# Low half of k's projection: minus the identity on TensorE and a ScalarE copy, in place of a VectorE subtraction

## Chip, cores and metric

One core of a Trainium2 chip runs one program that holds a whole transformer layer. The metric is the device time of one execution in microseconds (us). The engines are TensorE (PE in the profile, its weight loads PEld), VectorE (DVE), ScalarE (ACT), GpSimd (POOL) and SyncE (SP), which issues most transfers.

## What is computed

The input is 32 sequences of 256 tokens of 128 channels. Differential attention with 16 heads of 8 channels comes first, then a layer norm, a mixture of 8 experts (two per token) beside a shared feed-forward net, and a second layer norm. The change touches only the projections k1 and k2:

```python
q1 = heads(q1_w, hs)
q2 = heads(q2_w, hs)
k1 = heads(k1_w, hs)
k2 = heads(k2_w, hs)
...
att1 = jnp.einsum('bhqd,bhkd->bhqk', q1, k1) * scale
att2 = jnp.einsum('bhqd,bhkd->bhqk', q2, k2) * scale
att1 = jax.nn.softmax(jnp.where(causal, att1, neg), axis=-1)
att2 = jax.nn.softmax(jnp.where(causal, att2, neg), axis=-1)
...
y = jnp.einsum('bhqk,bhkd->bhqd', att, v)
```

## The kernel before

The program has two parts. The attention takes the first 900 us or so, the feed-forward net the rest; only the attention is touched.

**Number format.** A float32 product is made from fp32r pieces. Each operand is split in a high part (a copy rounded to fp32r) and a low part (what the rounding left). The projections q and k of one sequence, both maps side by side, are 128 x 512 in PSUM: q in `y_bank`, k in `n_bank`. Their high parts are `part_hi[0]` and `part_hi[1]`, their low parts `part_lo[0]` and `part_lo[1]`. SyncE then spreads the parts over the rows of `q_stack` and `k_stack`, so that one matmul of depth 31 or 32 sums the products of high and low (`scores`).

**The low part of q** is already made in the way the change gives to k: `take_high` adds minus the identity times `part_hi[0]` to `y_bank` on TensorE (L959), and ScalarE copies what is left (`low_q`, L609). The low part of k is a VectorE subtraction from `n_bank` (`low_k`, L799).

**The loop.** Every engine has its own instruction stream, written by the same loop: `for i in range(B + 4)`, and inside `for s in range(12)`, the slots. The stream runs in the order in which it is written, and semaphores tie the engines together. In iteration i the work of several sequences lies side by side: sequence i has its scores for the row maxima, sequence i - 1 its scores for the exponentials, i + 1 its projections, i + 2 its turned input, i - 2 to i - 4 their ends. The scores of each slot hold both kinds: `scores(i, s)` on TensorE waits for the exponential of slot s - 1 (`exp_done`), since `exp_pair` is one buffer, and for the maxima of the slot before but for the last one (`max_done`).

Around the change the streams are, for iteration i:

- TensorE: slot 4, scores, projection of q of i + 1. Slot 5, scores, projection of k, `take_high` (q). Slot 6, scores, `turn_x(i + 2)` (L936), `turn_x1(i - 4)` (L1107). Slot 7, scores, `gate(i - 4)` (L1115), `shift(i, 0)` (L1036), `transpose_heads(i - 3)` (L1085). Slot 8, scores, `attend(i - 1, 0)`.
- ScalarE: slot 4, exponential (L648), high part of q (L605), small norms of i - 2 and i - 4. Slot 5, exponential, high part of k (L605), low part of q (L609), `copy_x1` (L670). Slot 6, exponential, `save_x1` (L675, writes `xrt`), `high_x` (L599, writes `xT_hi`). Slot 7, exponential, `save_shift`, `save_heads`.
- VectorE: slot 6, `low_k` (L799), two maxima (L815), `variance` (L838). Slot 7, `low_x` (L795, writes `xT_lo`, waits for `xT_hi`), two maxima.

Who waits for these: `gate` waits for `xrt`; `transpose_heads` waits for `xT_lo`, as both use `m_bank`; `shift(i, 0)` waits for the low part of k (`k_part_done`), since it writes `n_bank`; SyncE's `spread_low` waits for it too and sends it to `k_stack`, which `scores(i + 1, 0)` reads some ten us later. The steps of `save_x1` and `gate` exist from i = 4 on, that of `high_x` up to i = 29.

Of the kernel before, what the change touches and what calls it, by code (L numbers as in the profile page):

```python
# [37 lines left out]
ACT = mybir.ActivationFunctionType  # L38
# [196 lines left out]
def attention(nc, sb, sem, banks, ident, bias, route, t):  # L235
# [18 lines left out]
    minus_ident = sb("minus_ident", [P, P], F32R)  # L254
# [19 lines left out]
    part_hi = [sb(f"part_hi{i}", [P, 2 * T], F32R) for i in range(2)]  # L274
    part_lo = [sb(f"part_lo{i}", [P, 2 * T], F32R) for i in range(2)]
# [31 lines left out]
    y_bank, m_bank, n_bank = banks[3][:, 0, :], banks[3][:, 1, :], banks[1][:, 1, :]  # L307
# [19 lines left out]
    xT_saved = sem("xT_saved")  # L327
    part_ready = sem("part_ready")
    part_hi_done = sem("part_hi_done")
    part_left = sem("part_left")  # L330
    q_part_done = sem("q_part_done")
    k_part_done = sem("k_part_done")
    stack_in = [[sem(f"{a}_stack_in{i}") for i in range(4)] for a in "qk"]
# [52 lines left out]
    live = lambda n: 0 <= n < B  # L386
# [9 lines left out]
    with blk as block:  # L396
# [190 lines left out]
        def _(act):  # L587
# [16 lines left out]
                    act.wait_ge(stack_in[j][(n - 1) % 4], STACK_IN * ((n - 1) // 4 + 1))  # L604
                nc.scalar.activation(part_hi[j][:], (y_bank, n_bank)[j], ACT.Copy).then_inc(part_hi_done, 1)  # L605

            def low_q(n):
                act.wait_ge(part_left, n + 1)
                nc.scalar.activation(part_lo[0][:], y_bank, ACT.Copy).then_inc(q_part_done, 1)  # L609

            def save_v(n):
                act.wait_ge(v_ready, n + 1)
# [67 lines left out]
            high_part(0, 0)  # L680
            save_v(0)
            high_part(0, 1)
            low_q(0)
            high_x(1)
            for i in range(2, 4):
                fill_stack(i)
            for i in range(B + 4):
                for s in range(SLOTS):
                    if s == 0 and i == 1:
                        for k in range(4):  # L690
                            act.wait_ge(stack_set[k], 32)
                    if live(i - 1):
                        exponential(i - 1, s)
                    if s == 3 and i == 0:
                        act.wait_ge(setup_dve, LAMBDAS)
                        nc.scalar.activation(lam_sum[:], lam_sum[:], ACT.Exp).then_inc(lam_exp, 1)
                    if s == 0 and live(i - 2):
                        save_y(i - 2, 2)
                    if s == 1 and live(i - 1):
                        save_shift(i - 1, 1)  # L700
                    if s == 2 and live(i - 2):
                        save_y(i - 2, 3)
                    if s == 2 and live(i - 1):
                        send_shift(i - 1, 1)
                    if s == 3 and live(i + 1):
                        save_v(i + 1)
                    if s == 4 and live(i + 1):
                        high_part(i + 1, 0)
                    if s == 4 and live(i - 2):
                        square_den(i - 2)  # L710
                    if s == 5 and live(i + 1):
                        high_part(i + 1, 1)
                        low_q(i + 1)
                    if s == 4 and live(i - 4):
                        normalize(i - 4)
                    if s == 5 and live(i - 4):
                        copy_x1(i - 4)
                    if s == 6 and live(i - 4):
                        save_x1(i - 4)
                    if s == 6 and live(i + 2):  # L720
                        high_x(i + 2)
                    if s == 7 and live(i):
                        save_shift(i, 0)
                    if s == 7 and live(i - 3):
                        save_heads(i - 3)
                    if s == 8 and live(i):
                        send_shift(i, 0)
                    if s == 8 and live(i - 1):
                        save_y(i - 1, 0)
                    if s in (9, 11) and split_at(i + 1) is not None:  # L730
                        weights_high(split_at(i + 1), (s - 9) // 2)
                    if s == 10 and live(i - 1):
                        save_y(i - 1, 1)
                    if s == 10 and route_at(i + 1) is not None:
                        route.exp_gap(act, route_at(i + 1))

        @block.vector
        def _(dve):
# [55 lines left out]
                dve.wait_ge(xT_hi_done, n + 1)  # L794
                nc.vector.tensor_sub(xT_lo[:], m_bank[:, 0:T], xT_hi[:]).then_inc(xT_saved, 1)  # L795

            def low_k(n):
                dve.wait_ge(part_hi_done, 2 * n + 2)
                nc.vector.tensor_sub(part_lo[1][:], n_bank, part_hi[1][:]).then_inc(k_part_done, 1)  # L799

            def maximum(n, s, b):

                o, j = s // 6, s % 6
# [64 lines left out]

            low_x(0)
            split_values()  # L870
            low_k(0)
            low_x(1)
            for i in range(B + 4):
                for s in range(SLOTS):
                    if s == 6 and live(i + 1):
                        low_k(i + 1)
                    if s == 7 and live(i + 2):
                        low_x(i + 2)
                    if s == 8 and live(i - 4):
# [40 lines left out]
        def _(pe):  # L920
            mm = nc.tensor.matmul
# [31 lines left out]
                                    xT_hi[:], xT_lo[:], m == 0)  # L953
                last.then_inc(part_ready, 1)

            def take_high(n):

                pe.wait_ge(part_hi_done, 2 * n + 1)
                mm(y_bank, minus_ident[:], part_hi[0][:], start=False, stop=True, skip_group_check=True  # L959
                   ).then_inc(part_left, 1)  # L960

            def values(n):
                pe.wait_ge(xT_saved, n + 1)
# [163 lines left out]
            project(0, 0)  # L1127
            values(0)
            project(0, 1)
            take_high(0)  # L1130
            turn_x(1)
            for i in range(B + 4):
                for s in range(SLOTS):
# [15 lines left out]
                        project(i + 1, 0)  # L1149
                    if s == 5 and live(i + 1):  # L1150
                        project(i + 1, 1)
                        take_high(i + 1)
                    if s == 4 and route_at(i) is not None:
                        if route_at(i) == 0:
                            pe.wait_ge(route.set_dve, 1)
# [557 lines left out]
```

## Time and profile before

| | |
|---|---|
| median of three runs | 1400.38 us |
| lowest run | 1393.97 us |
| the profiled execution, its own time | 1400.41 us |
| its span, from the first instruction to the last | 1398.4 us |
| mean granted TensorE clock, share of full | 0.949 |
| busy share PE / DVE / ACT / POOL | 87% / 75% / 69% / 64% |

The profiled execution lies on the median to 0.03 us, and 2.0 us of its time lie outside the span. In the attention one iteration of the loop takes about 26 us. A timeline row gives start and duration; several instructions of a kind can be merged (x2), and the bracket is the idle time of that engine ahead of the row with what ended it. Durations of neighbours on one engine overlap by about a tenth of a microsecond, so the step from start to start is what an added instruction costs. PEclk is the granted clock of TensorE as a share of full speed; 1.00 is 2.4 GHz and 0.50 is 1.2 GHz.

### The profile page before, as it was taken

The numbers are of one execution on the slowest core, as the hardware profiler recorded it, in microseconds if no ns is written. First come the engines' busy times: TensorE is split into PE (matmuls) and PEld (weight loads), VectorE is DVE, ScalarE is ACT, GpSimd is POOL, SyncE is SP. The second block draws the span as 40 slices with busy tenths as digits, with TensorE's granted clock in tenths as the row PEclk, the third lists the DMA queues.
The fourth block names the chain that finished last, engine by engine and source line by source line (L and its number), as shares of the span: only waits on it lengthen the run. The fifth ranks groups of instructions, "written<-read, shape, count | busy, mean of one in ns | idle before, by whom it ended". The sixth has DMA issues, their size and how long they took to land. (4 is left out here: it accounts for less than half of the span.)

```text
span 1398.4 us, 31271 instructions
## 1 busy us (share of the span) xinstructions
PE 1222.8 (87%) x10633; PEld 819.5 (59%) x10633; DVE 1046.5 (75%) x2377; ACT 963.4 (69%) x1516; POOL 900.6 (64%) x1447
## 2 busy tenths in 40 slices
PE   4889999999999989999999998843899999999874
PEld 3555655655655655565565565522677777777652
DVE  4677878888988977888987887423766666677897
ACT  1366777777777776677777777522687888888776
POOL 1156675688689687688778778763225555555676
PEclk9999999999999999999999998766899999999988
DMA  4222332242233233133223312013636666663453
GB/s 144 88 78 86 110 111 74 72 155 82 95 133 110 79 122 121 63 105 135 100 88 114 107 65 72 21 33 106 227 130 223 229 226 226 224 228 117 143 161 103
DMA packets 112230, 171.51 MB, mean 123 GB/s; under 512 B 13157, under 2 KB 61207, under 8 KB 106954
## 3 DMA queue, kind: packets, MB, share of 16 engines
q1 hardware_dynamic: 100554, 149.42, 31.3%
q0 software_dynamic: 9088, 16.94, 3.6%
q10 hardware_dynamic: 2432, 3.15, 0.6%
q8 instruction: 88, 1.44, 0.4%
q14 instruction: 68, 0.56, 0.1%
HBM read 78.83 MB, written 38.97 MB: 84 GB/s over the span
## 5 line engine op out<-in xcount | busy, mean ns | idle before, releaser
L815 DVE TENSOR_REDUCE maxima<-pair 128x2 f32<-128x512 f32 (+1 forms) x768 | 492.9, 683 | 140.4 <-PE pair L1023 138.5
L648 ACT ACTIVATE probs<-pair 128x1024 f32<-128x1024 f32 x384 | 392.6, 1022 | 101.8 <-PE pair L1012 97.1
L509 POOL TENSOR_SCALAR_AFFINE_SELECT probs<-probs 128x512 f32<-128x512 f32 (+1 forms) x384 | 300.6, 791 | 199.3 <-ACT probs L648 197.1
L1004 PE MATMUL pair<-k_stack,q_stack 31*128 31x256 f32 (+1 forms) x2048 | 223.7, 314 | 73.3 <-ACT probs L648 49.2
L1004 PEld LDWEIGHTS pair<-k_stack,q_stack 31*128 31x128 f32 x2048 | 154.4, 193 | 181.4 <-DVE maxima L815 125.4
L1421 POOL DMA_INDIRECT y_dram<-y_row,xin x156 | 153.9, 987 | 152.9 <-DVE y_row L1567 111.8
L1602 DVE TENSOR_TENSOR h_lo<-h,h_hi 128x512 fp32r<-128x512 f32 x220 | 164.4, 751 | 86.4 <-ACT h_hi L1484 86.3
L1012 PE MATMUL pair<-q_stack,k_stack 32*128 32x128 f32 (+1 forms) x2048 | 222.4, 315 | 3.6 <-ACT probs L648 3.6
L1063 PE MATMUL pair<-probs,v_aug 128*32 128x512 f32 (+1 forms) x2048 | 201.7, 513 | 0.0
L1023 PE MATMUL pair<-causal,ident_bf 128*128 128x256 bf16 (+1 forms) x768 | 185.2, 324 | 0.0
L632 ACT ACTIVATE y_sb<-pair 128x512 f32<-128x512 f32 x128 | 76.4, 597 | 116.7 <-PE pair L1063 116.7
L1012 PEld LDWEIGHTS pair<-q_stack,k_stack 32*128 32x128 f32 x2048 | 150.4, 192 | 7.8 <-ACT probs L648 4.5
L130 POOL DMA_INDIRECT xs_dram<-rec,slot_i x128 | 129.1, 1009 | 39.6 <-issue 25.1
L1484 ACT ACTIVATE h_hi<-h 128x512 fp32r<-128x512 f32 x220 | 139.1, 632 | 7.0
L1063 PEld LDWEIGHTS pair<-probs,v_aug 128*32 128x32 f32 x2048 | 54.9, 112 | 117.1 <-issue 106.0
L1481 ACT ACTIVATE h<-pair,bias_block 128x512 f32<-128x512 f32 x156 | 105.9, 679 | 0.1
L1455 ACT ACTIVATE x_hi<-pair 128x512 fp32r<-128x512 f32 x55 | 32.9, 599 | 84.9 <-PE pair L1640 83.7
L1074 PE MATMUL pair<-ident,y_sb 128*128 128x128 f32 x512 | 80.5, 280 | 2.1 <-ACT y_sb L632 2.0
L1631 PE MATMUL pair<-h_hi,w_block 128*128 128x512 f32 x156 | 65.7, 421 | 4.5
L1074 PEld LDWEIGHTS pair<-ident,y_sb 128*128 128x128 f32 x512 | 57.0, 142 | 21.3 <-ACT y_sb L632 10.2
L1631 PE MATMUL pair<-x_hi,w_block 128*128 128x512 f32 x156 | 68.3, 438 | 0.0
L1023 PEld LDWEIGHTS pair<-causal,ident_bf 128*128 128x128 bf16 x768 | 44.0, 98 | 37.6 <-issue 3.1
(209 smaller groups left out, 2405.4 us busy)
## 6 DMA issues: line engine op xcount, KB each, us to landing
w_block<-w_dram SPq DMA_DIRECT2D x39, 1024.0 KB, 5.0
q_stack<-part_hi SPq DMA_DIRECT2D x64, 256.0 KB, 2.9
k_stack<-part_hi SPq DMA_DIRECT2D x64, 256.0 KB, 2.9
xin<-xs_dram SPq DMA_DIRECT2D x39, 260.0 KB, 4.7
q_stack<-part_lo SPq DMA_DIRECT2D x32, 256.0 KB, 3.1
k_stack<-part_lo SPq DMA_DIRECT2D x32, 256.0 KB, 3.4
w_block<-y_dram SPq DMA_DIRECT2D x16, 512.0 KB, 4.3
w_dram<-fw_hi SPq DMA_DIRECT2D x9, 512.0 KB, 3.2
```

The source lines that it names most:

```text
L509: nc.gpsimd.affine_select(out=v, in_=v, compare_op=ALU.is_ge, fill=0.0, base=0, pattern=[[0, v.shape[1]], [1, P]], channel_multiplier=-1). ...
L648: nc.scalar.activation(probs[s // 6][:, s % 6].rearrange("p b q -> p (b q)"), exp_pair[:].rearrange("p b q -> p (b q)"), ACT.Exp, scale=SC ...
L815: nc.vector.reduce_max(dst, src, AX.X).then_inc(max_done, 1)
L1004: mm(max_bank[(c + b) % 3][:, a * w:(a + 1) * w], q[r, g, at:at + P], k[r, g, m * T:m * T + w], start=(a == 0), stop=False, skip_group_che ...
L1012: last = mm(exp_pair[:, b, a * w:(a + 1) * w], k[r, g, at:at + P], q[r, g, at:(m + 1) * T], start=(a == 0), stop=(a == (3 if both else 1)) ...
L1023: mm(dst, ident_bf[:], causal[:].unsqueeze(1).broadcast_to([P, dst.shape[1], P]), start=False, stop=True, skip_group_check=True).then_inc( ...
L1063: last = mm(dst, v_aug[n % 4][:, kt, 4 * g + u, :], rhs, start=(kt == 0), stop=(kt == 1))
L1074: last = nc.tensor.transpose(m_bank[:, k * P:(k + 1) * P], y_sb[g % 2][:, k * P:(k + 1) * P], ident[:])
L1421: nc.gpsimd.indirect_dma_start(y_dram[:], bass.IndirectOffsetOnAxis(ap=x[:, k, C:C + 1].bitcast(I32), axis=0), y_row[b % 2][:, k, :], None ...
L1484: nc.scalar.activation(h_hi[c % 4][:], h[c % 4][:], ACT.Copy).then_inc(hi_done, 1)
L1602: nc.vector.tensor_sub(h_lo[c % 4][:], h[c % 4][:], h_hi[c % 4][:]).then_inc(lo_done, 1)
L1631: mm(dst, a_lo, b_hi, start=first, stop=False)
```

## The change

`low_k` on VectorE (32 subtractions of 128 x 512) goes away. `take_high` and `low_part` take a second argument j: with j = 1, TensorE adds minus the identity times `part_hi[1]` to `n_bank`, and ScalarE copies the rest to `part_lo[1]`. The semaphore `part_left` becomes two. In the loop the TensorE step stands in slot 6, right behind the scores, and the ScalarE step in slot 6, right behind the exponential. Ahead of the loop both stand behind those of q.

```diff
--- before.py
+++ after.py
@@ -327,7 +327,8 @@
     xT_saved = sem("xT_saved")
     part_ready = sem("part_ready")
     part_hi_done = sem("part_hi_done")
-    part_left = sem("part_left")
+    q_part_left = sem("q_part_left")
+    k_part_left = sem("k_part_left")
     q_part_done = sem("q_part_done")
     k_part_done = sem("k_part_done")
     stack_in = [[sem(f"{a}_stack_in{i}") for i in range(4)] for a in "qk"]
@@ -604,9 +605,10 @@
                     act.wait_ge(stack_in[j][(n - 1) % 4], STACK_IN * ((n - 1) // 4 + 1))
                 nc.scalar.activation(part_hi[j][:], (y_bank, n_bank)[j], ACT.Copy).then_inc(part_hi_done, 1)
 
-            def low_q(n):
-                act.wait_ge(part_left, n + 1)
-                nc.scalar.activation(part_lo[0][:], y_bank, ACT.Copy).then_inc(q_part_done, 1)
+            def low_part(n, j):
+                act.wait_ge((q_part_left, k_part_left)[j], n + 1)
+                nc.scalar.activation(part_lo[j][:], (y_bank, n_bank)[j], ACT.Copy
+                                     ).then_inc((q_part_done, k_part_done)[j], 1)
 
             def save_v(n):
                 act.wait_ge(v_ready, n + 1)
@@ -680,7 +682,8 @@
             high_part(0, 0)
             save_v(0)
             high_part(0, 1)
-            low_q(0)
+            low_part(0, 0)
+            low_part(0, 1)
             high_x(1)
             for i in range(2, 4):
                 fill_stack(i)
@@ -710,7 +713,9 @@
                         square_den(i - 2)
                     if s == 5 and live(i + 1):
                         high_part(i + 1, 1)
-                        low_q(i + 1)
+                        low_part(i + 1, 0)
+                    if s == 6 and live(i + 1):
+                        low_part(i + 1, 1)
                     if s == 4 and live(i - 4):
                         normalize(i - 4)
                     if s == 5 and live(i - 4):
@@ -794,10 +799,6 @@
                 dve.wait_ge(xT_hi_done, n + 1)
                 nc.vector.tensor_sub(xT_lo[:], m_bank[:, 0:T], xT_hi[:]).then_inc(xT_saved, 1)
 
-            def low_k(n):
-                dve.wait_ge(part_hi_done, 2 * n + 2)
-                nc.vector.tensor_sub(part_lo[1][:], n_bank, part_hi[1][:]).then_inc(k_part_done, 1)
-
             def maximum(n, s, b):
 
                 o, j = s // 6, s % 6
@@ -868,12 +869,9 @@
 
             low_x(0)
             split_values()
-            low_k(0)
             low_x(1)
             for i in range(B + 4):
                 for s in range(SLOTS):
-                    if s == 6 and live(i + 1):
-                        low_k(i + 1)
                     if s == 7 and live(i + 2):
                         low_x(i + 2)
                     if s == 8 and live(i - 4):
@@ -953,11 +951,11 @@
                                     xT_hi[:], xT_lo[:], m == 0)
                 last.then_inc(part_ready, 1)
 
-            def take_high(n):
-
-                pe.wait_ge(part_hi_done, 2 * n + 1)
-                mm(y_bank, minus_ident[:], part_hi[0][:], start=False, stop=True, skip_group_check=True
-                   ).then_inc(part_left, 1)
+            def take_high(n, j):
+
+                pe.wait_ge(part_hi_done, 2 * n + j + 1)
+                mm((y_bank, n_bank)[j], minus_ident[:], part_hi[j][:], start=False, stop=True, skip_group_check=True
+                   ).then_inc((q_part_left, k_part_left)[j], 1)
 
             def values(n):
                 pe.wait_ge(xT_saved, n + 1)
@@ -1127,7 +1125,8 @@
             project(0, 0)
             values(0)
             project(0, 1)
-            take_high(0)
+            take_high(0, 0)
+            take_high(0, 1)
             turn_x(1)
             for i in range(B + 4):
                 for s in range(SLOTS):
@@ -1149,7 +1148,9 @@
                         project(i + 1, 0)
                     if s == 5 and live(i + 1):
                         project(i + 1, 1)
-                        take_high(i + 1)
+                        take_high(i + 1, 0)
+                    if s == 6 and live(i + 1):
+                        take_high(i + 1, 1)
                     if s == 4 and route_at(i) is not None:
                         if route_at(i) == 0:
                             pe.wait_ge(route.set_dve, 1)
```

ScalarE, slots 5 to 7 of one iteration from i = 4 on, from the low part of q to the exponential of slot 7 (`rec` is `copy_x1`'s record); before:

```order
L609 ACTIVATE part_lo<-pair 128x512
L670 ACTIVATE rec<-rec 128x2x128
L648 ACTIVATE probs<-pair 128x1024
L675 ACTIVATE xrt<-pair 128x256
L599 ACTIVATE xT_hi<-pair 128x256
L648 ACTIVATE probs<-pair 128x1024
```

and now:

```order
L610 ACTIVATE part_lo<-pair 128x512
L672 ACTIVATE rec<-rec 128x2x128
L650 ACTIVATE probs<-pair 128x1024
L610 ACTIVATE part_lo<-pair 128x512
L677 ACTIVATE xrt<-pair 128x256
L600 ACTIVATE xT_hi<-pair 128x256
L650 ACTIVATE probs<-pair 128x1024
```

One more `part_lo<-pair` stands between the exponential of slot 6 and `xrt`; `xrt`, `xT_hi` and the exponential of slot 7 move back by one instruction.

TensorE, from the end of slot 6's scores to the first scores of slot 7 (`x_in` is turned by `turn_x`, `rec` by `turn_x1`); before:

```order
L1012 MATMUL pair<-q_stack,k_stack 128x256
L1023 MATMUL pair<-causal,ident_bf 128x2x128 x2
L936 MATMUL pair<-ident,x_in 128x128 x2
L1107 MATMUL pair<-ident,rec 128x128 x2
L1004 MATMUL pair<-k_stack,q_stack 128x256
L1012 MATMUL pair<-q_stack,k_stack 128x256
```

and now:

```order
L1010 MATMUL pair<-q_stack,k_stack 128x256
L1021 MATMUL pair<-causal,ident_bf 128x2x128 x2
L957 MATMUL pair<-part_hi,minus_ident 128x512
L934 MATMUL pair<-ident,x_in 128x128 x2
L1105 MATMUL pair<-ident,rec 128x128 x2
L1002 MATMUL pair<-k_stack,q_stack 128x256
L1010 MATMUL pair<-q_stack,k_stack 128x256
```

One matmul of 128 x 512 with the weights `minus_ident` stands between the scores' causal masks and the two transposes.

## Rows read from the trace of the kernel before

**Rows 1.** The page: span, and part 1, busy time of each engine.

```profile
span 1398.4 us, 31271 instructions
...
PE 1222.8 (87%) x10633; PEld 819.5 (59%) x10633; DVE 1046.5 (75%) x2377; ACT 963.4 (69%) x1516; POOL 900.6 (64%) x1447
```

**Rows 2.** Table of windows, 400 to 700 us: busy us and instructions of each engine, PEclk, DMA.

```profile
400.00:700.00 300.00, 277.38 (x3067) 175.18 (x3071) 248.54 (x605) 218.65 (x333) 237.74 (x423) 0.97 0.31 105
```

**Rows 3.** Waits in 400 to 700 us: engine, line, released by: us, times, longest.

```profile
PE pair L1004 <- ACT probs L648: 17.5, 29, 1.4
...
PE pair L1004 <- DVE maxima L815: 2.2, 7, 0.4
DVE y_var L838 <- POOL y_sq L517: 2.0, 2, 1.0
```

**Rows 4.** Timeline of ScalarE, i = 14, slots 5 to 7: start us, us, instruction [idle].

```profile
408.65 1.01 ACT L648 ACTIVATE probs<-pair 128x1024 f32<-128x1024 f32 x1
409.56 0.59 ACT L605 ACTIVATE part_hi<-pair 128x512 fp32r<-128x512 f32 x1
410.03 0.60 ACT L609 ACTIVATE part_lo<-pair 128x512 fp32r<-128x512 f32 x1
410.51 0.43 ACT L670 ACTIVATE rec<-rec 128x256 f32<-128x256 f32 x1
410.82 1.03 ACT L648 ACTIVATE probs<-pair 128x1024 f32<-128x1024 f32 x1
411.72 0.40 ACT L675 ACTIVATE xrt<-pair 128x256 f32<-128x256 f32 x1
411.98 0.42 ACT L599 ACTIVATE xT_hi<-pair 128x256 fp32r<-128x256 f32 x1
412.58 1.03 ACT L648 ACTIVATE probs<-pair 128x1024 f32<-128x1024 f32 x1 [0.17 <-PE pair L1012]
```

**Rows 5.** Timeline of TensorE in the same stretch: its matmuls.

```profile
408.88 0.39 PE L959 MATMUL pair<-part_hi,minus_ident 128*128 128x512 f32 x1
409.81 0.35 PE L1004 MATMUL pair<-k_stack,q_stack 31*128 31x256 f32 x1 [0.53 <-ACT probs L648]
...
410.47 0.38 PE L936 MATMUL pair<-ident,x_in 128*128 128x128 f32 x2
...
412.00 0.35 PE L1004 MATMUL pair<-k_stack,q_stack 31*128 31x256 f32 x1 [0.85 <-ACT probs L648]
...
413.28 0.63 PE L1085 MATMUL pair<-ident,y_out 128*128 128x128 f32 x4
```

**Rows 6.** Timeline of TensorE in the same stretch: its weight loads.

```profile
412.56 0.53 PEld L1115 LDWEIGHTS pair<-gate_w,xrt 128*128 128x128 f32 x4
...
413.84 0.18 PEld L1004 LDWEIGHTS pair<-k_stack,q_stack 31*128 31x128 f32 x1 [0.17 <-issue]
```

**Rows 7.** Timeline of VectorE, i = 14, and the next low part of k.

```profile
410.18 0.69 DVE L799 TENSOR_TENSOR part_lo<-pair,part_hi 128x512 fp32r<-128x512 f32 x1 [0.73 <-ACT part_hi L605]
...
412.57 0.41 DVE L795 TENSOR_TENSOR xT_lo<-pair,xT_hi 128x256 fp32r<-128x256 f32 x1
...
436.23 0.69 DVE L799 TENSOR_TENSOR part_lo<-pair,part_hi 128x512 fp32r<-128x512 f32 x1 [0.73 <-ACT part_hi L605]
```

**Rows 8.** Timeline of the queue of SyncE, low part of k sent.

```profile
413.04 0.56 SPq L425 DMA_DIRECT2D k_stack<-part_lo  x1
```

**Rows 9.** Windows of 26 us, 146 to 848 us, clock fallen: first and last of four.

```profile
250.00:276.00 26.00, 24.61 (x261) 15.15 (x259) 21.40 (x58) 17.31 (x26) 16.54 (x32) 0.87 0.19 69
...
718.00:744.00 26.00, 24.20 (x248) 14.73 (x241) 18.36 (x42) 17.36 (x28) 22.91 (x40) 0.87 0.28 94
```

**Rows 10.** Table of windows of 2 us inside the first of these.

```profile
253.00:255.00 2.00, 2.00 (x18) 1.55 (x17) 0.36 (x2) 0.97 (x2) 1.51 (x7) 0.50 0.68 252
```

**Rows 11.** Timeline of VectorE: low parts of k on both sides of that fall.

```profile
249.27 0.69 DVE L799 TENSOR_TENSOR part_lo<-pair,part_hi 128x512 fp32r<-128x512 f32 x1
...
278.71 0.68 DVE L799 TENSOR_TENSOR part_lo<-pair,part_hi 128x512 fp32r<-128x512 f32 x1
```

## Prediction

> **What bounds the kernel now.** I read the page first: TensorE is busy for 87% of the span, VectorE for 75%, ScalarE for 69% [rows 1]. The change touches only the attention, so I looked at a steady stretch of it: between 400 and 700 us TensorE is busy for 277.4 of 300 us, VectorE for 248.5 and ScalarE for 218.7 [rows 2]. TensorE is nearly full, and what matters is what ends its 22.6 us of idle time. The table of waits tells: 17.5 us ended with ScalarE's exponential, only 2.2 us with VectorE's maxima [rows 3]. VectorE, which the change relieves, holds TensorE up almost never.
>
> Then I took the timeline of one iteration, i = 14, engine by engine. On ScalarE the rows from the exponential of slot 5 (408.65) to `xT_hi` (411.98) stand without idle time [rows 4]: exponential, high part of k, low part of q, `copy_x1`, exponential, `xrt`, `xT_hi`. On TensorE the two large idle pieces of the iteration fall in the same stretch: 0.53 us ahead of the scores of slot 6 and 0.85 us ahead of those of slot 7, each ended by an exponential [rows 5]. An iteration takes 436.23 - 410.18 = 26.05 us [rows 7], so 11.5 of them lie in 300 us, and 1.38 us each makes 15.9 of the 17.5 us. The reader is to see that in slots 5 and 6 ScalarE is the bound, and that the change puts its new instruction there.
>
> **VectorE's subtraction removed.** One of 0.69 us goes in each of 32 sequences [rows 7], 22 us of VectorE in all. What it could free is the maxima of slot 6 and, through them, TensorE. But the scores of slot 7 are released by the exponential of slot 6 (410.82 + 1.03 = 411.85, start 412.00) [rows 4, 5], which does not depend on VectorE. Worth: nothing in the steady iterations. The end for the range is the 2.2 us of 300 above, over 780 us of steady attention at most 6 us.
>
> **TensorE's matmul added.** It has the shape of L959, 0.39 us from start to end [rows 5]. It stands behind the scores of slot 6, where the two transposes begin at 410.47. Its input, the high part of k, is ready at 409.56 + 0.59 = 410.15 [rows 4], so it does not wait. Behind it TensorE is idle for 0.85 us until 412.00 [rows 5]. So even 0.39 us are hidden: nothing on the path. If that cover were gone it would cost 0.39 us in each of 31 iterations, 12 us. What follows it are `turn_x`, read by `xT_hi` not before 411.98, and `turn_x1`, read by `xrt` not before 411.72; both have time.
>
> **ScalarE's copy added.** An instruction of this shape takes 0.60 us, and its neighbour starts 410.51 - 410.03 = 0.48 us after it [rows 4]. I use the step of 0.48. It comes behind the exponential of slot 6, so this exponential and the scores that wait for it stay. The copy starts at 411.72; the matmul that it waits for starts at 410.47 and ends by 410.86. Behind it, everything moves by 0.48:
>
> - `xrt` ends at 412.20 + 0.40 = 412.60 and not at 412.12. `gate`'s weights load at 412.56 [rows 6]. An exponential that ends at 411.85 releases matmuls that start at 412.00, so 0.11 to 0.15 us pass from engine to engine; `gate` can load at 412.71. It is 0.15 us late, and with it all that TensorE has queued behind it: `shift`, `transpose_heads`, the scores of slot 8.
> - `xT_hi` ends at 412.46 + 0.42 = 412.88, so `low_x` runs from 412.91 to 413.32, not from 412.57 [rows 7]. `transpose_heads` waits for it; it begins at 413.28 now [rows 5] and at 413.43 by `gate` alone. Covered by the 0.15 above.
> - The exponential of slot 7 has 0.17 us of idle time ahead of it [rows 4]. With a step of 0.31 behind a 256-wide instruction (410.82 - 410.51) it starts at 412.77 instead of 412.58 and ends at 413.80; the scores of slot 8 can start at 413.95, where `gate`'s delay already puts them at 413.99 (413.84 [rows 6] + 0.15). Covered too.
>
> So one iteration loses 0.15 us. Later in the iteration ScalarE waits for TensorE, not the other way round, and nothing takes the 0.15 us back. All three readers exist together in i = 4 to 29, 26 iterations. In five of them the place is covered by another delay: in four the clock falls right there (below), and in two, one of them the same, VectorE waits for GpSimd's squares [rows 3] ahead of `low_x`. 21 x 0.15 = +3.2 us. The ends: nothing, if the gaps absorb it, and the whole step without any slack, 26 x 0.48 = +12.5 us.
>
> The Trainium skill, "ScalarE: Activation LUTs", section "What ACT_TABLE_LOAD costs", gives a copy of N columns 186 ns + 0.833 N with 93 ns of overlap between neighbours; an estimate from it for 512 columns is a step of 0.52 us, and the sum would be 21 x 0.19 = 4.0 us instead of 3.2.
>
> **The low part of k for its readers.** It is ready at 411.72 + 0.60 = 412.32, not at 410.87. SyncE sends it at 413.04, behind three other issues [rows 8], and `shift` comes only after `gate`. Both find it ready: nothing. Ahead of the loop the new pair delays `turn_x(1)` and the copy by under 1 us, while TensorE still waits for the first stacks: nothing.
>
> **The clock.** Between 146 and 848 us the granted clock falls in four places [rows 9] to 0.50, that is 1.2 GHz [rows 10]. Each fall comes just behind the two idle pieces of slots 6 and 7. One costs 278.71 - 249.27 - 26.05 = 3.4 us [rows 7, 11]. The new matmul fills up to 0.39 of the 1.38 us of idle time there, 28%. If the falls go down with it, one of four is missing: -3.4 us. The ends are four missing, -13.6 us, and none.
>
> The Trainium skill, "TensorE: Matmul & The Clock Gate", section "A second HAM failure mode: psum-queue depth-cycling", says that frequent short idle stretches between groups of matmuls make the clock swing between its two levels. By that rule this change, which adds a short wait ahead of `gate`, could bring more falls; it is the rival below.
>
> **Sum.** The span of 1398.4 us and 2.0 us outside it make 1400.4 us, which is also the median of the three runs. 1400.4 + 3.2 - 3.4 = 1400.2 us.
>
> **Rivals.**
>
> 1. *ScalarE's step is paid in full.* For it: the stretch from 408.65 on has no idle time on ScalarE [rows 4]. Against it: 0.17 us ahead of the exponential and the idle time behind `xT_hi` are slack. 1400.4 + 12.5 = 1412.9 us. Chance 0.13.
> 2. *All falls of the clock at this place go away.* For it: they stand nowhere else in the steady part. Against it: the first piece of 0.53 us is not filled, and a new wait of 0.15 us follows. 1400.4 + 3.2 - 13.6 = 1390.0 us. Chance 0.15.
> 3. *The clock falls more often (slower).* The new wait ahead of `gate` stands just behind the 0.85 us. From 8 more falls on (28 us less 3.2, by 3.4) it is slower by over 2%; in every second of the 22 iterations that have none now, 11 more make 1400.4 + 3.2 + 37.4 = 1441 us. Against it: the matmul fills more than the wait adds. Chance 0.05.
> 4. *VectorE is the bound after all.* Then 0.69 us x 31 = 21 us come off: 1379 us. For it: VectorE is busy for 83% of the stretch, and in the iterations with routing it starts the subtraction late. Against it: 2.2 us of waits in 300. Chance 0.04.
>
> **How the numbers follow.** The forecast, 1400.2 us, has the remaining chance, 0.63; its own range, from no fall less to two fewer and from 0 to twice the 3.2 us, is 1394 to 1407. The range for 8 in 10 takes in the second rival and most of the first: 1390 to 1411 us. 2%, 28 us, is about what a measurement of this kernel tells from no change. Over 2% faster needs the fourth rival and fewer falls together: 0.02. Over 2% slower is the third rival and a little for what I don't see: 0.06. Within 2%: 0.92.
>
> **What the profile after would show.** Right: in a steady iteration the scores of slot 7 still wait some 0.6 us for the exponential of slot 6; a low part stands between this exponential and `xrt`; `gate` begins about 0.15 us later behind the scores of slot 7; the iteration takes 26.2 us; three or so falls of the clock between 146 and 848 us. Wrong: an iteration of 26.5 us or more (rival 1), of 25.4 (rival 4), or windows at a low clock in many iterations (rival 3).

## The result

| | before | after |
|---|---|---|
| median, 14 runs each | 1402.08 us | 1395.43 us |
| span of the profiled execution | 1398.4 us | 1394.8 us |
| its own time | 1400.41 us | 1396.51 us |

The ratio of the runs is 0.9953, with a 95% interval of 0.9937 to 0.9969: 0.3% to 0.6% faster, a small gain but clear of noise. (One of the 14 executions before took 1744.93 us; without it the median would be 1401.75.) Every later comparison is a ratio with its own runs of the kernel before.

### The profile page after: what moved, and what is told of

It is laid out like the page before. It is cut to its first block and busy times, and to the rows that moved or that the text cites. A ratio compares the mean times of both kernels' runs of the same rounds, so it can differ in the third digit from the quotient of the medians.

```text
span 1394.8 us, 31335 instructions
## 1 busy us (share of the span) xinstructions
PE 1226.3 (88%) x10665; PEld 820.3 (59%) x10665; DVE 1026.7 (74%) x2345; ACT 974.3 (70%) x1548; POOL 902.8 (65%) x1447
## 5 line engine op out<-in xcount | busy, mean ns | idle before, releaser
L1002 PE MATMUL pair<-k_stack,q_stack 31*128 31x256 f32 (+1 forms) x2048 | 220.2, 311 | 65.8 <-ACT probs L650 32.0
L1072 PEld LDWEIGHTS pair<-ident,y_sb 128*128 128x128 f32 x512 | 57.0, 142 | 21.5 <-ACT y_sb L634 10.3
```

The source lines that it names most:

```text
L1002: mm(max_bank[(c + b) % 3][:, a * w:(a + 1) * w], q[r, g, at:at + P], k[r, g, m * T:m * T + w], start=(a == 0), stop=False, skip_group_che ...
```

## The profile after

The page after, its span and busy times, against [rows 1]:

```profile
span 1394.8 us, 31335 instructions
...
PE 1226.3 (88%) x10665; PEld 820.3 (59%) x10665; DVE 1026.7 (74%) x2345; ACT 974.3 (70%) x1548; POOL 902.8 (65%) x1447
```

VectorE lost 19.8 us of work, ScalarE gained 10.9, TensorE 3.5. None of this tells why the span fell by 3.6 us.

The waits of TensorE between 400 and 700 us, against [rows 3], and one wait that had no row before:

```profile
PE pair L1002 <- ACT probs L650: 10.6, 23, 1.0
...
PE pair L1002 <- DVE maxima L816: 6.7, 12, 0.7
...
DVE xT_lo L800 <- ACT xT_hi L600: 4.6, 10, 0.5
```

TensorE's idle time ahead of scores is 17.3 us, where it was 19.7. That some of it is now put down to the maxima is a matter of which semaphore came last by a hair: in the timeline below the exponential of slot 6 and the maxima both end at 406.34. What is new is the last row: `low_x` waits for ScalarE's `xT_hi` in ten of the iterations, nearly half a microsecond each.

Iteration i = 14 again, after the change. ScalarE from the exponential of slot 6 on, against [rows 4]:

```profile
405.30 1.04 ACT L650 ACTIVATE probs<-pair 128x1024 f32<-128x1024 f32 x1
406.21 0.62 ACT L610 ACTIVATE part_lo<-pair 128x512 fp32r<-128x512 f32 x1
406.69 0.42 ACT L677 ACTIVATE xrt<-pair 128x256 f32<-128x256 f32 x1
406.95 0.43 ACT L600 ACTIVATE xT_hi<-pair 128x256 fp32r<-128x256 f32 x1
407.21 1.08 ACT L650 ACTIVATE probs<-pair 128x1024 f32<-128x1024 f32 x1
```

VectorE in the same stretch, against [rows 7]:

```profile
405.05 1.29 DVE L816 TENSOR_REDUCE maxima<-pair 128x2 f32<-128x512 f32 x2 [1.12 <-PE pair L1021]
406.26 0.67 DVE L839 TENSOR_REDUCE y_var<-y_sq 128x32 f32<-128x512 f32 x1
407.41 0.42 DVE L800 TENSOR_TENSOR xT_lo<-pair,xT_hi 128x256 fp32r<-128x256 f32 x1 [0.48 <-ACT xT_hi L600]
```

TensorE's matmuls, against [rows 5]:

```profile
406.49 0.35 PE L1002 MATMUL pair<-k_stack,q_stack 31*128 31x256 f32 x1 [0.69 <-DVE maxima L816]
...
407.16 0.61 PE L1113 MATMUL pair<-gate_w,xrt 128*128 128x8 f32 x4
...
408.09 0.63 PE L1083 MATMUL pair<-ident,y_out 128*128 128x128 f32 x4
```

and its weight loads, against [rows 6] (the second row is `transpose_heads`):

```profile
407.15 0.52 PEld L1113 LDWEIGHTS pair<-gate_w,xrt 128*128 128x128 f32 x4
...
408.06 0.42 PEld L1083 LDWEIGHTS pair<-ident,y_out 128*128 128x128 f32 x4 [0.35 <-issue]
```

Take the start of the scores of slot 7 as zero, 412.00 before and 406.49 after. `gate`'s weights load at +0.56 before and +0.66 after. `xT_hi` starts at -0.02 and at +0.46. `low_x` starts at +0.57, then at +0.92, and has to wait 0.48 us. `transpose_heads` starts at +1.28 [rows 5], then at +1.60. So the delay of 0.3 us arises in the step from `xT_hi` to `low_x` to `transpose_heads`. `low_x` ends at 407.83 and the weights of `transpose_heads` load at 408.06, 0.23 us later. With this step `low_x`, which ended at 412.98 before the change, let TensorE go on at 413.21, and the matmuls began at 413.28. So `low_x` was all but the last of their waits already, with less than 0.1 us to spare.

The 0.23 us are not VectorE's release alone. i = 6, a plain iteration without routing work; the kernel before, the scores of slot 7 and the weights of `transpose_heads`:

```profile
199.10 0.35 PE L1004 MATMUL pair<-k_stack,q_stack 31*128 31x256 f32 x1 [0.85 <-ACT probs L648]
...
200.24 0.47 PEld L1085 LDWEIGHTS pair<-ident,y_out 128*128 128x128 f32 x4
```

and the same two with `low_x` after the change:

```profile
195.19 0.35 PE L1002 MATMUL pair<-k_stack,q_stack 31*128 31x256 f32 x1 [0.69 <-DVE maxima L816]
...
196.11 0.42 DVE L800 TENSOR_TENSOR xT_lo<-pair,xT_hi 128x256 fp32r<-128x256 f32 x1 [0.48 <-ACT xT_hi L600]
...
196.65 0.42 PEld L1083 LDWEIGHTS pair<-ident,y_out 128*128 128x128 f32 x4 [0.24 <-issue]
```

Here the weights load 0.12 us after the end of `low_x` (196.53), and so it is in each of i = 4 to 8; from i = 9 on it is 0.22 us or more. The code has a difference at just this place: `transpose_heads` waits for `route.rank_read` behind its wait for `xT_lo`, and this wait exists only from i = 9 on. That the one more wait takes the 0.11 us fits, but no run takes it out. Against the scores of slot 7 the weights load at +1.14 before and at +1.46 after, 0.32 us later, as in i = 14.

The starts of `xT_hi` at i = 6 and 7 are one plain iteration apart:

```profile
195.65 0.43 ACT L600 ACTIVATE xT_hi<-pair 128x256 fp32r<-128x256 f32 x1
...
221.93 0.43 ACT L600 ACTIVATE xT_hi<-pair 128x256 fp32r<-128x256 f32 x1
```

26.28 us, where the kernel before has 225.08 - 199.09 = 25.99 there. In the iterations with other work beside them the difference is mostly smaller: 0.1 to 0.3 us, nothing at i = 11 and 23, and at i = 15 and 17 the changed kernel is 0.45 and 0.26 us shorter. Over the 23 iterations from i = 4 to 28 that can be compared without a fall of the clock (the second profiles below and the matmul alone fill in for those with one) it is 3.5 us in all. Yet the kernel is faster. The clock tells where the time went. The windows of 26 us, 146 to 848 us, in which the granted clock is under 1.00 (before: [rows 9], two of four; the columns are as in [rows 2]):

```profile
406.00:432.00 26.00, 24.66 (x261) 14.69 (x261) 19.52 (x47) 18.75 (x30) 22.24 (x39) 0.93 0.22 76
...
458.00:484.00 26.00, 24.05 (x256) 14.04 (x255) 21.68 (x58) 17.90 (x27) 14.79 (x31) 0.93 0.30 99
...
510.00:536.00 26.00, 23.01 (x226) 13.91 (x225) 16.74 (x40) 16.20 (x27) 21.89 (x40) 0.87 0.38 131
...
744.00:770.00 26.00, 24.23 (x261) 14.94 (x254) 18.61 (x43) 18.16 (x30) 23.27 (x39) 0.93 0.39 134
```

Before, the four windows have 0.87, 0.80, 0.87 and 0.87: 26 x (0.13 + 0.20 + 0.13 + 0.13) = 15.3 us of full clock lost. After: 26 x (0.07 + 0.07 + 0.13 + 0.07) = 8.8 us. There are as many falls, but three of them are half as long as the usual one, and the one near 520 us is shorter too. I sum windows of 2 us from 130 to 850 us in the same way in what follows, and call it the lost clock: 15.4 us before, 8.5 after. It is not time itself: a fall that loses 3.4 us of clock makes its iteration some 3.0 us longer. One fall more stands ahead of that stretch: the kernel before loses 1.7 us between 120 and 126 us, at i = 3, which takes 27.99 us against 26.27 in the changed kernel.

The mean granted clock of the whole execution, 0.949 before and 0.945 after, does not show this. Ahead of 130 us the clock is low for a stretch that differs from profile to profile (3.4 us lost before and 10.3 after, 13.7 and 1.7 in the second profiles), and the loop starts when it does all the same: the first `xT_hi` inside it stands at 39.3 and 38.8 us, 39.5 and 39.1 in the second profiles.

## Experiments

My theory by then: the change does two things to one place. ScalarE's copy lengthens the plain iteration by 0.28 us through `xT_hi` and `low_x`; TensorE's matmul fills idle time, keeps the clock up and gives more back. The rival: the subtraction that VectorE no longer does brings the gain.

### The matmul alone

```diff
+            def fill_pe(n):
+                pe.wait_ge(k_part_done, n + 1)
+                mm(n_bank, minus_ident[:], part_hi[1][:], start=False, stop=True, skip_group_check=True)
...
                     if s == 6 and live(i - 4):
                         turn_x1(i - 4)
+                    if s == 6 and live(i + 1):
+                        fill_pe(i + 1)
```

> The kernel before, plus the added TensorE matmul alone (minus the identity times the high part of k into n_bank, behind turn_x1 in slot 6, once VectorE has read the bank). VectorE's subtraction and ScalarE stay. If the gain comes from filled idle time, and so from fewer or shorter falls of the clock: a steady iteration stays at 26.0 us and the median drops by 5 us or more (before about 1402, this 1392 to 1397). If the gain comes from the subtraction that VectorE no longer does: no change, 1402 within 2 us.

Measured: 1392.83 us, ratio 0.9946 (0.9929 to 0.9963). A plain iteration takes 25.97 us. The idle time ahead of the scores of slot 7 falls from 0.85 to 0.57 us:

```profile
406.20 0.50 PE L964 MATMUL pair<-part_hi,minus_ident 128*128 128x512 f32 x1
407.28 0.35 PE L1008 MATMUL pair<-k_stack,q_stack 31*128 31x256 f32 x1 [0.57 <-ACT probs L648]
```

The lost clock between 130 and 850 us is 8.5 us, where it was 15.4. Work that serves nothing, put into an idle gap of TensorE, makes the kernel faster by as much as the whole change does, while a plain iteration keeps its length. VectorE's subtraction is still there.

### The ScalarE copy alone

```diff
+            def spare_copy(n):
+                act.wait_ge(k_part_done, n + 1)
+                nc.scalar.activation(spare[:], n_bank, ACT.Copy).then_inc(spare_done, 1)
...
+                    if s == 6 and live(i + 1):
+                        spare_copy(i + 1)
                     if s == 4 and live(i - 4):
                         normalize(i - 4)
...
                 if o == 0:
                     wait(pe, k_part_done, upto(n + 1))
+                    wait(pe, spare_done, max(0, min(n + 1, B - 1)))
```

> The kernel before, plus a ScalarE copy of n_bank (128 x 512) to a spare tile behind the exponential of slot 6, at the place of the changed kernel's copy. VectorE's subtraction stays, no matmul is added. Theory, that the copy delays xT_hi, low_x and transpose_heads: a steady iteration of 26.27 us, 0.28 over before, and 5 to 8 us more in all (1407 to 1410). Rival, that the copy is free and something else lengthened the iteration: 26.0 us, 1402.

Measured: 1412.76 us, ratio 1.0085 (1.0060 to 1.0109), slower by more than I expected. A plain iteration takes 26.26 us, as the theory has it. But the clock falls in twelve places between 130 and 850 us, one after the other; the windows over three of them:

```profile
144.00:152.00 8.00, 8.00 (x64) 4.59 (x64) 3.65 (x8) 4.42 (x9) 5.86 (x18) 0.57 0.66 226
226.00:234.00 8.00, 8.00 (x65) 4.66 (x59) 3.41 (x8) 4.34 (x8) 5.50 (x18) 0.57 0.59 200
308.00:316.00 8.00, 8.00 (x66) 4.57 (x63) 3.49 (x8) 4.43 (x9) 6.60 (x19) 0.57 0.63 210
```

29.0 us of clock are lost there, 13.6 more than before. The profiled execution was the slowest of the six, 1417.9 us, so the median execution lost less. Of the 12.6 us between the medians some 4 are the longer iterations (an estimate, from the same sum over iterations in the next experiment, 4.4 us); the rest goes with the clock. The third rival of the prediction, more falls, is what the copy does on its own; the matmul keeps the changed kernel from it.

### Both additions, and the subtraction kept

The matmul of the first experiment and the copy of the second, the copy now released by the matmul (`k_left`):

```diff
+                mm(n_bank, minus_ident[:], part_hi[1][:], start=False, stop=True, skip_group_check=True
+                   ).then_inc(k_left, 1)
...
+            def spare_copy(n):
+                act.wait_ge(k_left, n)
+                nc.scalar.activation(spare[:], n_bank, ACT.Copy).then_inc(spare_done, 1)
```

> The kernel before with its subtraction on VectorE kept, and beside it the added matmul (behind turn_x1, once VectorE has read the bank) and the added ScalarE copy (to a spare tile, behind the exponential of slot 6, once the matmul is done). It does both additions of the change and not the removal. If the removal of the subtraction is worth nothing: the changed kernel's time, 1395 within 2, and an iteration of 26.27 us. If the removal carries the gain: 1400 or more.

Measured: 1397.24 us, just above the 1393 to 1397 of the first theory, but against a kernel before of 1401.52: ratio 0.9965 (0.9948 to 0.9981). A plain iteration takes 26.28 us. The interval overlaps with that of the change, 0.9937 to 0.9969. Taking the subtraction off VectorE is worth 0.1% as the medians stand, and can't be told from nothing by them. The timelines show a little: the sum over the 23 iterations is 4.4 us and not 3.5, most of it at i = 15 and 17, which are 0.28 and 0.26 us longer than in the changed kernel. The gain of the change is in what it adds, not in what it removes.

### The copy behind `xT_hi`

```diff
-                    if s == 6 and live(i + 1):
-                        low_part(i + 1, 1)
...
                     if s == 6 and live(i + 2):
                         high_x(i + 2)
+                    if s == 6 and live(i + 1):
+                        low_part(i + 1, 1)
```

> The changed kernel with ScalarE's copy of the low part of k placed behind xT_hi in slot 6, ahead of the exponential of slot 7. Theory, that the 0.28 us per iteration come through xT_hi and low_x: xT_hi is back at its old place and only the exponential of slot 7 is 0.14 us late; an iteration of 26.05 to 26.15 us, 3 to 6 us less than the changed kernel (about 1391). Rival, that ScalarE's step is paid whatever its place: 26.27 us, no change.

Measured: 1390.84 us, ratio 0.9930 (0.9905 to 0.9954), a plain iteration of 26.15 us. The interval overlaps with that of the change; the length of the iteration is what tells. In i = 14, ScalarE:

```profile
405.86 0.41 ACT L677 ACTIVATE xrt<-pair 128x256 f32<-128x256 f32 x1
406.12 0.42 ACT L600 ACTIVATE xT_hi<-pair 128x256 fp32r<-128x256 f32 x1
406.39 0.64 ACT L610 ACTIVATE part_lo<-pair 128x512 fp32r<-128x512 f32 x1
406.87 1.08 ACT L650 ACTIVATE probs<-pair 128x1024 f32<-128x1024 f32 x1
```

VectorE, and below it the weights of `transpose_heads`:

```profile
406.58 0.42 DVE L800 TENSOR_TENSOR xT_lo<-pair,xT_hi 128x256 fp32r<-128x256 f32 x1
```

```profile
407.42 0.42 PEld L1083 LDWEIGHTS pair<-ident,y_out 128*128 128x128 f32 x4
```

`xT_hi` is back at -0.02 against the scores of slot 7 (406.14), `low_x` at +0.44, and the weights of `transpose_heads` load at +1.28: it no longer waits for `low_x`, which ended 0.42 us earlier. The 0.16 us that remain over the kernel before come through the exponential of slot 7, which starts at +0.73 and started at +0.58. In a plain iteration (i = 5) the exponentials of slots 6, 7 and 8 start at 0, 1.75 and 3.68 us before, and at 0, 1.91 and 3.86 us here; from slot 8 on the distances are the same. So 0.13 of the 0.29 us were the path through `low_x`, and the rest is the one through this exponential, right behind it.

### `copy_x1` out of ScalarE's stretch

```diff
-                    if s == 5 and live(i - 4):
-                        copy_x1(i - 4)
...
+                    if s == 9 and live(i - 4):
+                        copy_x1(i - 4)
                     if s in (9, 11) and split_at(i + 1) is not None:
                         weights_high(split_at(i + 1), (s - 9) // 2)
```

> The changed kernel with ScalarE's copy_x1 (0.31 us from start to start) moved from slot 5, inside the stretch where ScalarE is the bound, to slot 9, where it waits for TensorE. If the exponential of slot 6 is bound by ScalarE's stream: an iteration of about 25.96 us, 0.31 less, and some 8 us less in all than the changed kernel (about 1387). If another wait takes its place: less than 3 us.

Measured: 1384.94 us, ratio 0.9892 (0.9869 to 0.9915). A plain iteration takes 25.94 us, 0.34 less than in the changed kernel: ScalarE's stream was the bound from slot 5 to the exponential of slot 6. The lost clock is 1.7 us.

The same move in the kernel before, which still subtracts on VectorE:

> The kernel before, with copy_x1 alone moved to slot 9. Theory A, that VectorE's chain (subtraction, two maxima, variance, low_x) ends at the same time whatever ScalarE does, so that the subtraction is what holds low_x once ScalarE is relieved: the iteration stays at 25.9 to 26.0 us and the median at 1397 to 1401. Theory B, that ScalarE alone holds the place: 0.31 us less per iteration, 25.68 us, and a median of about 1391.

Measured: 1393.82 us, ratio 0.9955 (0.9935 to 0.9975). A plain iteration takes 25.92 us, which is theory A. VectorE in i = 14:

```profile
406.15 0.69 DVE L799 TENSOR_TENSOR part_lo<-pair,part_hi 128x512 fp32r<-128x512 f32 x1 [0.73 <-ACT part_hi L605]
406.75 1.28 DVE L815 TENSOR_REDUCE maxima<-pair 128x2 f32<-128x512 f32 x2
407.95 0.68 DVE L838 TENSOR_REDUCE y_var<-y_sq 128x32 f32<-128x512 f32 x1
408.54 0.41 DVE L795 TENSOR_TENSOR xT_lo<-pair,xT_hi 128x256 fp32r<-128x256 f32 x1
```

ScalarE's `xT_hi` ends at 407.64 + 0.42 = 408.06, but `low_x` starts at 408.54, with no idle time: subtraction, maxima and variance hold it. Here the subtraction stands in the chain that ends last. The median is lower than theory A's 1397 to 1401 all the same, as the lost clock is 8.5 us and not 15.4. That part I had not expected.

### Both moves, with and without VectorE's subtraction

The changed kernel with both moves:

> The changed kernel with copy_x1 in slot 9 and ScalarE's copy of the low part of k behind xT_hi. With copy_x1 out of the way the exponential of slot 6 is 0.31 us earlier; if then only the path through xT_hi and low_x held the rest (0.11 us of the 0.28 came back when the copy went behind xT_hi), the iteration falls from 25.95 to about 25.85 us and the median from 1385 to about 1382. Rival: with copy_x1 gone ScalarE has slack behind xT_hi, and the order of the two no longer matters: 1385 within 1.5.

Measured: 1382.36 us, ratio 0.9870 (0.9845 to 0.9895), a plain iteration of 25.84 us, both as the first theory had them. The interval overlaps with that of `copy_x1` alone.

The kernel before with `copy_x1` in slot 9 and the matmul of the first experiment:

> The kernel before with copy_x1 in slot 9 and the added matmul behind turn_x1, VectorE's subtraction kept and no copy added on ScalarE. Against the changed kernel with both moves (1382, iteration 25.87) it tells what moving the low part off VectorE is worth once ScalarE is relieved. If VectorE's chain to low_x holds the iteration at 25.92: 1385 to 1388. If the move off VectorE is worth nothing even then: 1382.

Measured: 1392.71 us, ratio 0.9930 (0.9911 to 0.9949), slower than I expected in either case. A plain iteration takes 25.93 us, next to 25.84. The iterations in which VectorE has routing work differ more: from i = 8, 11 and 12 to the next they take 26.25, 26.74 and 26.26 us, against 26.05, 26.47 and 26.06. The lost clock is 6.8 us against 3.4 (the sum to 850 us gives 5.3 for both moves, but 1.9 of it is the start of a fall near the end of the attention that every kernel has, in most of them behind 850 us). I have not split the 10 us further. The two kernels differ by 0.6%. VectorE's subtraction is the likely cause, but it is not the only difference: this one has no copy on ScalarE, which should have helped it, its matmul stands behind `turn_x1` and not ahead of `turn_x`, and more clock is lost. So that the move off VectorE pays once ScalarE is relieved is likely and its size open; in the changed kernel as it stands it can't be told from nothing.

### More TensorE work in the gap

The changed kernel, `turn_x`'s transposes done twice:

```diff
-                for k in range(NQT):
+                for k in [*range(NQT)] * (2 if n > 1 else 1):
                     last = nc.tensor.transpose(m_bank[:, k * P:(k + 1) * P], x_in[n % 2][:, k, :], ident[:])
```

> The changed kernel with the two transposes of turn_x done twice, from n = 2 on: some 0.2 us more of TensorE work in the idle time ahead of the scores of slot 7, with the same result. If filled idle time keeps the clock up: the iteration stays at 26.27 us, the falls at i = 15, 17 and 28 of the profile (1.5 to 2 us each) go, and the median drops by 3 to 6 us to about 1391. If the clock has nothing to do with it: 1395, or more by up to 0.2 us an iteration.

(The falls named there are at i = 14, 16 and 27 by the count used in the rest of the text.) Measured: 1392.07 us, ratio 0.9928 (0.9900 to 0.9955). The plain iteration keeps its length, 26.26 us, and the three falls are gone; one stands at 834 us instead, and 5.1 us of clock are lost. That is as expected, but it does not show that the added work did it: the interval overlaps with that of the change, and the second profile of the changed kernel, below, has no falls at i = 14 and 16 either and loses 5.1 us too. With the same edit on top of both moves nothing more is gained:

> The changed kernel with both moves (copy_x1 in slot 9, the low part of k behind xT_hi) and the transposes of turn_x done twice. If the extra TensorE work removes what falls are left: 1379 to 1381, under both earlier kernels. If none are left at slots 6 and 7 and the work is only in the way: 1382 or up to 3 us more.

Measured: 1382.28 us, ratio 0.9860 (0.9838 to 0.9883), against 1382.36 and 0.9870. A plain iteration takes 26.00 us, 0.16 more, while the lost clock goes from 3.4 to 1.7 us (without the fall near 850 us): longer iterations and a higher clock about cancel, as far as one profile of each can say.

### A second look at each kernel

> The kernel before, unchanged, for a second profile: how much the places where the clock falls vary from one execution to the next. If the falls belong to the idle stretch of slots 6 and 7: a steady iteration of 26.0 us, and again three to five falls of about 3 us between 146 and 848 us, at other iterations. If they belong to fixed places in the program: i = 8, 18, 20 and 26 again.

The lost clock is 15.4 us again. Four falls: i = 15, 18, 20 and 26. Three of them stand where they stood in the first profile, only the one at i = 8 went to i = 15. The windows over the four:

```profile
434.00:440.00 6.00, 5.23 (x38) 3.46 (x42) 3.46 (x7) 3.80 (x7) 5.17 (x14) 0.58 0.80 273
516.00:526.00 10.00, 9.15 (x66) 5.18 (x66) 5.27 (x10) 5.59 (x10) 8.76 (x22) 0.54 0.74 259
574.00:580.00 6.00, 5.70 (x42) 3.74 (x46) 3.98 (x9) 3.72 (x7) 4.43 (x17) 0.57 0.60 223
734.00:740.00 6.00, 5.14 (x40) 3.65 (x43) 3.83 (x8) 4.16 (x8) 4.93 (x16) 0.61 0.75 274
```

So the places are not drawn anew in each execution, nor are they all fixed. The fall at 120 to 126 us is there again too (i = 3 takes 28.06 us). The falls come behind the gap of slots 6 and 7. At i = 18 the first piece of that gap is longer than elsewhere, in the first profile

```profile
516.35 0.35 PE L1004 MATMUL pair<-k_stack,q_stack 31*128 31x256 f32 x1 [1.36 <-ACT probs L648]
```

and 1.52 us in this one. At i = 20 and 26 it is the usual 0.52 to 0.55 us, and the kernel with both moves has 1.40 us there at i = 18 and no fall. What chooses the iteration is still open.

> The changed kernel, unchanged, for a second profile. A steady iteration of 26.27 us as in the first; if the falls are fewer and shorter with the added matmul, again no more than three of 1.5 to 2 us beside the one that all kernels show near 520 us.

5.1 us of clock lost, in two falls: the one near 520 us that both kernels have, and that at 760 us, as in the first profile. i = 3 takes 26.26 us.

The executions side by side (lost clock in us of full clock between 130 and 850 us, worked out from windows of 2 us; the iteration from the starts of `xT_hi`, i = 6 to 7). One execution was profiled of each kernel, two of the first two, so a difference of one fall in a row means little:

| kernel | ratio | plain iteration | lost clock |
|---|---|---|---|
| before | 1 | 25.99, 26.00 | 15.4, 15.4 |
| changed | 0.9953 | 26.28, 26.28 | 8.5, 5.1 |
| matmul alone | 0.9946 | 25.97 | 8.5 |
| copy alone | 1.0085 | 26.26 | 29.0 |
| both, subtraction kept | 0.9965 | 26.28 | 5.1 |
| copy behind `xT_hi` | 0.9930 | 26.15 | 5.1 |
| `copy_x1` later | 0.9892 | 25.94 | 1.7 |
| both moves | 0.9870 | 25.84 | 5.3, of it 1.9 the start of the fall near 850 us |

## Why the prediction was right or wrong

The forecast of 1400.2 us was "no change"; the measured 1395.43 lies inside 1390 to 1411 and within 2%, but it is a gain clear of noise that I had not forecast. Step by step:

- **What bounds the kernel.** Held: ScalarE is the bound in slots 5 and 6. Moving `copy_x1` out of it gave 0.34 us an iteration, its whole step of 0.31 and a little.
- **VectorE's subtraction is worth nothing.** Held for this change, but for some 0.9 us in all at a few iterations: with it kept, the time can't be told apart. It does not hold in general. With `copy_x1` moved, VectorE's chain holds `low_x`, and then the removal matters.
- **The matmul is hidden.** Held: 25.97 us with it alone, 25.99 without.
- **The copy costs 0.15 us an iteration.** Wrong in size: 0.28 us in plain iterations. The step that failed is the bullet on `xT_hi`: "`transpose_heads` waits for it; it begins at 413.28 now and at 413.43 by `gate` alone. Covered by the 0.15 above." The end of `low_x` came as forecast, 1.34 us behind the scores of slot 7 (forecast 1.32). But 413.43 allows 0.11 us from there to `transpose_heads`, and in i = 14 it took 0.23 (407.83 to 408.06) to the weights and 0.26 to the matmuls. In i = 4 to 8 the 0.12 us fit, but there the weights had loaded at +1.14 before the change, not at +1.25 as in i = 14, so they still come 0.32 us later. The delay of `gate`, which I took for the path, was 0.10 us in either. The bullet on the exponential of slot 7 was right: it makes the second path of 0.16 us.
- **The copy in sum, +3.2 us.** Near the measured 3.5 us over 23 iterations, and that is luck: 21 iterations of 0.15 were to give it, and what gives it is 0.2 to 0.3 us in most of them, nothing or a gain in four.
- **Ready for its readers.** Held: the copy ends at 406.21 + 0.62 = 406.83, and `shift` comes behind `gate`, which loads at 407.15.
- **The clock, -3.4 us.** The mechanism was right, the size was not. A full fall costs 3.0 to 3.1 us (before, i = 26 to 27 takes 29.12 us, i = 27 to 28 takes 26.03), close to my 3.4, which set i = 8 against i = 14; without a fall i = 8 takes 26.26 us. But I expected one fall fewer of four. What happened is that three of them became shorter, 1.5 to 2 us each, and in the second profile there were two; the lost clock went from 15.4 to 8.5 and 5.1 us, 7 to 10 us less. Where I went wrong is the step "If the falls go down with it, one of four is missing": I counted falls and took their length as fixed, and I did not count the one at i = 3.
- **The rivals.** The first (ScalarE's step in full) did not happen: 0.28 of 0.48. The second (all falls gone) came half true, and it is the direction in which the time moved. The third is real, but for the copy alone: 29.0 us of lost clock. The fourth did not happen in this kernel. Of the signs, the wait ahead of slot 7 (0.69 us for 0.6) and the 26.28 us (for 26.2) came near; `gate` was 0.10 us late, not 0.15.

The rule cited from the Trainium skill, "TensorE: Matmul & The Clock Gate", section "A second HAM failure mode: psum-queue depth-cycling", is that frequent short idle stretches between groups of matmuls make the clock swing between its levels. These runs agree: with the gap of slots 6 and 7 as it was and a longer wait behind it the profile shows 29.0 us of lost clock, with 0.28 us of the gap filled 8.5, against 15.4.

In sum, from `xT_hi` of i = 4 to that of i = 29 the kernel before takes 670.4 and 670.1 us in its two profiles, the changed one 670.4 and 667.4. With 3.5 to 4 us lost to the copy, the clock gave back some 4 and 7 us there, and 1.7 more at i = 3: 6 to 9 us, where I had 3.4. Both terms had the right sign, and the larger error was on the side of the gain.

## What to carry to other kernels

In this kernel a short idle gap of TensorE cost more than its length, because the clock fell behind it and stayed at half for some microseconds. Where a profile shows such falls, try to fill the gap, even with work that serves nothing, or shorten what causes it. Before adding an instruction to an engine's stream, look for the one in the same stretch that nobody waits for and move it: moving `copy_x1` gave 0.6% on top of the change, and 0.45% on the kernel before, as much as the change itself. And when a step moves behind another, read the time between the two engines at that very place and in more than one iteration, and count the waits that stand there; a gap that the profile calls "issue" or does not call idle may still be a wait.

## What the runs showed that I had not expected

- A useless matmul of 128 x 512 in each iteration made the kernel faster, 0.9946 (0.9929 to 0.9963), by fewer and shorter falls of the clock: 8.5 us lost and not 15.4.
- One ScalarE copy of 0.6 us without that matmul made the kernel 0.85% slower; its profiled execution, the slowest of six, had twelve falls instead of four.
- From VectorE's end to TensorE's weight load it took 0.12 us in i = 4 to 8, and 0.23 us from i = 9 on, where one more wait stands between them.
- In two profiles of the kernel before, three of four falls came at the same iterations.
